# Cross attention of layer 0: scores over 64 channels at a time, masked query copies on POOL

**Profile.** How to read it: one execution, slowest core, us unless ns; L and a number is a source line. 1 busy time by engine, 2 the same in 40 slices (tenths; PEclk the granted TensorE clock), 3 DMA queues, 4 the chain that set the end, 5 groups by cost and what they waited for, 6 DMA issues and landing times. The chain is left out here.

```text
span 1297.4 us, 34332 instructions; the slowest of 8 cores (1273.4 to 1297.4 us)
## 1 busy us (share of the span) xinstructions
PE 1071.7 (83%) x14970; PEld 677.4 (52%) x14970; DVE 989.5 (76%) x1465; ACT 655.7 (51%) x964; POOL 381.7 (29%) x301
## 2 busy tenths in 40 slices
PE   5789999988999889993899999976628997956577
PEld 3456666655666666662444444434415665624464
DVE  3998888846788788875776479989973696979764
ACT  2555555565565566542222279879932553423221
POOL 1465555532324433442000022214620011114420
PEclk9898888888889899876799999996758997977589
DMA  6111111130122211101210033262428368411100
GB/s 150 50 51 50 51 50 34 49 101 19 48 74 67 74 58 44 37 19 50 58 41 9 1 106 96 93 185 97 154 58 240 101 200 224 136 27 53 53 11 17
DMA packets 55441, 98.50 MB, mean 76 GB/s; under 512 B 14492, under 2 KB 17660, under 8 KB 53916
## 3 DMA queue, kind: packets, MB, share of 16 engines
q1 hardware_dynamic: 55292, 96.31, 25.3%
HBM read 75.58 MB, written 20.71 MB: 74 GB/s over the span
## 5 line engine op out<-in xcount | busy, mean ns | idle before, releaser
L1836 PE MATMUL f0g_ps_w<-f0x_xqT,f0u_wgu 128*128 128x512 f16 (+1 forms) x1056 | 233.3, 381 | 6.1 <-ACT f0g_up L1898 4.7
L1836 PEld LDWEIGHTS f0g_ps_w<-f0x_xqT,f0u_wgu 128*128 128x128 f16 (+1 forms) x1056 | 105.6, 101 | 129.1 <-ACT f0g_up L1898 7.7
L1457 POOL TENSOR_TENSOR a_pr<-a_pr,a_cross_rs 128x1024 f32<-128x1024 f32 x32 | 60.5, 1910 | 152.2 <-DVE a_cross_rs L1322 152.2
L2115 POOL TENSOR_SCALAR f_inner<-f0g_gate_count,f0g_gate_par 128x512 f32<-128x512 uint16 (+1 forms) x44 | 33.7, 767 | 216.0 <-ACT f0g_gate_count L1888 216.0
L1154 ACT ACTIVATE a_pr<-a_sc 128x1024 f32<-128x1024 f32 x32 | 33.8, 1058 | 108.2 <-DVE a_sc L1312 108.0
L941 PEld LDWEIGHTS a_ps_s<-a_kp,a_full 32*64 32x64 f32 x4096 | 73.6, 148 | 26.4 <-issue 26.2
L941 PE MATMUL a_ps_s<-a_kp,a_full 32*64 32x32 f32 x4096 | 78.6, 231 | 8.6 <-issue 8.6
L825 PE MATMUL a_ps_qkv<-a_w_all,f0w_wd 128*128 128x256 f16 (+1 forms) x384 | 79.6, 368 | 7.1 <-DVE f0w_wd L57 7.1
L1308 DVE TENSOR_REDUCE a_cross_mx<-a_ps_s 128x32 f32<-128x1024 f32 x32 | 39.1, 1222 | 45.7 <-PE a_ps_s L941 45.6
L1877 ACT ACTIVATE f_inner<-f0g_ps_w 128x512 f32<-128x512 f32 (+1 forms) x44 | 26.2, 597 | 90.9 <-PE f0g_ps_w L1836 90.9
L2001 DVE TENSOR_REDUCE f0g_gate_ends<-f_inner 128x1 f32<-128x512 f32 (+1 forms) x44 | 30.1, 684 | 46.0 <-ACT f_inner L1877 45.8
(11 more groups left out here) (338 smaller groups left out, 2688.1 us busy)
## 6 DMA issues: line engine op xcount, KB each, us to landing
up_scratch<-f0g_up SPq DMA_DIRECT2D x40, 256.0 KB, 2.8
f0x_xqT<-up_scratch SPq DMA_DIRECT2D x10, 1024.0 KB, 4.8
x_after<-a_xn SPq DMA_DIRECT2D x32, 256.0 KB, 2.2
h_stage<-in_latent_q SPq DMA_DIRECT2D x8, 1024.0 KB, 9.0
h_stage<-in_latent_o SPq DMA_DIRECT2D x8, 1024.0 KB, 8.5
a_xt<-in_x SPq DMA_DIRECT2D x16, 256.0 KB, 3.5
a_xt<-x_after SPq DMA_DIRECT2D x16, 256.0 KB, 2.8
f0u_xg<-x_after SPq DMA_DIRECT2D x16, 256.0 KB, 2.9
```

What stands on the lines that cost most here:

```text
L1457: nc.gpsimd.tensor_tensor(part, part, cross.per_row(cross.rs, g).unsqueeze(2).broadcast_to([P, 2 * cross.SLOTS, cross.SPAN]), ALU.mult).th ...
L1836: mm = pe.matmul(ps_w[0:r, bank, :], wgu[:, a, m, c, it * P:it * P + r], xqT[:, g, b, c, :], start=(c, a, b) == products[0], stop=(c, a, b ...
```

**Timings so far.**

- measured time, median of 3 runs: 1298.52 us (1293.37 to 1374.95)
- profiled execution, span of its slowest core: 1297.4 us (cores from 1273.4)
- whole span: PE, DVE, ACT, POOL busy: 1071.7, 989.5, 655.7, 381.7 us
- stage of the cross attention on core 4: about 284 to 576 us
- granted PE clock, mean over that stage: 0.88

**Task.**

```python
def _L0_xattn_ref(x, cond, Wq, bq, Wk, bk, Wv, bv, Wo, bo):
    HEADS, WINDOW = 8, 16
    B, C, T = x.shape                       # 32, 64, 512
    q, k, v = (pointwise convolutions of x, cond, cond)     # [B, 64, 512]
    k, v = (padded by 8 on the left, 7 on the right)
    idx = jnp.arange(T)[:, None] + jnp.arange(W)[None, :]
    k_win = k[:, :, idx].reshape(B, H, hd, T, W)
    ...
    dots = jnp.einsum('bhdt,bhdtw->bhtw', qh, k_win) * scale
    attn = jax.nn.softmax(dots, axis=-1)
    out = jnp.einsum('bhtw,bhdtw->bhdt', attn, v_win)
    return _pointwise(Wo, bo, out)
```

**Patch.** The masked query copies become eight, one for each head of a sequence, in one buffer instead of two. ACT copies the projected query out of PSUM once, with its bias, and POOL multiplies it with eight masks. A score matmul now runs over the 64 channels of a sequence and gives eight heads times 16 queries: 128 output rows. The slots are dealt out differently (blocks 2n + g of sequence e go to 2g + e), and the matmuls with the values read the turned probabilities accordingly.

```diff
-        n = 2 * NBLK * QH * W
-        self.q = at_wide[:, 0:n].rearrange("p (t n h a) -> p t n h a", t=2, n=NBLK, h=QH)
+        n = NBLK * self.H * W
+        self.q = at_wide[:, 0:n].rearrange("p (n h a) -> p n h a", n=NBLK, h=self.H)
...
                     for n in range(cross.SLOTS):
-                        for u in range(2):
-                            for r in (2 * g, 2 * g + 1):
-                                at, part = cross.W * (2 * n + u), slice(32 * r, 32 * r + 32)
-                                mm = pe.matmul(cross.ps_s[64 * u:64 * u + 64, r, n, :], cross.q[part, turn % 2, 2 * n + u, :, :].rearrange("p h a -> p (h a)"),
-                                               cross.kp[part, turn % 2, at:at + cross.SPAN], start=False, stop=n == cross.SLOTS - 1)
+                        for e in range(2):
+                            at, part = cross.W * (2 * n + g), slice(64 * e, 64 * e + 64)
+                            mm = pe.matmul(cross.ps_s[:, 2 * g + e, n, :], cross.q[part, 2 * n + g, :, :].rearrange("p h a -> p (h a)"),
+                                           cross.kp[part, turn % 2, at:at + cross.SPAN], start=False, stop=n == cross.SLOTS - 1)
...
-                                               cross.vT[part, turn % 2, u, c, 32 * r:32 * r + 32], cross.pT(turn)[part, r, c, 64 * u:64 * u + 64],
+                                               cross.vT[part, turn % 2, u, c, 32 * r:32 * r + 32],
+                                               cross.pT(turn)[part, 2 * u + r // 2, c, 64 * (r % 2):64 * (r % 2) + 64],
...
                 def keep_q(turn):
                     act.wait_ge(cross.q_done, turn)
-                    if turn > 2:
-                        act.wait_ge(cross.scored, 2 * (turn - 2))
-                    for h in range(cross.QH):
-                        ins = nc.scalar.activation(cross.q[:, turn % 2, :, h, :], cross.bank("q", turn).rearrange("p (n a) -> p n a", a=cross.W), ACT.Identity, bias=cross.q_bias[:, h:h + 1],
-                                                   scale=cross.head_mask[:, h:h + 1])
-                    ins.then_inc(cross.q_ready, 1)
+                    if turn > 1:
+                        act.wait_ge(cross.q_ready, turn - 1)
+                    nc.scalar.activation(cross.q_plain[:, :], cross.bank("q", turn), ACT.Identity, bias=cross.bias[:, 0:1]).then_inc(cross.q_kept, 1)
...
+                def spread_q(turn):
+
+                    pool.wait_ge(cross.q_kept, turn)
+                    if turn > 1:
+                        pool.wait_ge(cross.scored, 2 * (turn - 1))
+                    for h in range(cross.H):
+                        ins = nc.gpsimd.tensor_scalar(cross.q[:, :, h, :], cross.q_plain[:, :].rearrange("p (n a) -> p n a", a=cross.W),
+                                                      cross.head_mask8[:, h:h + 1], 1.0, ALU.mult, ALU.mult)
+                    ins.then_inc(cross.q_ready, 1)
...
+                    if t == NT - 1:
+                        pool.wait_ge(cross.consts, cross.N_CONST)
+                        spread_q(1)
                 norm.root_and_shift(pool, NT, m_half)
+                spread_q(2)
                 cross_normalised(1)
                 for t in cross.TURNS[2:]:
                     if cross.real(t - 2):
                         norm.root_and_shift(pool, NT + t - 2, m_half)
+                    if cross.real(t + 2):
+                        spread_q(t + 2)
                     if cross.real(t + 1):
                         cross_normalised(t + 1)
```

More of the change, by code:

```diff
@@ L495 @@
     CR = 4
-    N_CONST = 16 * 4
+    N_CONST = 16 * 5
     TURNS = range(-1, NT + 3)
@@ L505, in __init__ @@
         self.head_mask = s.sb("head_mask", [P, QH])
-        self.q_bias = s.sb("q_bias", [P, QH])
+        self.head_mask8 = s.sb("head_mask8", [P, self.H])
+        self.q_plain = s.sb("q_plain", [P, D])
         self.wts = s.sb("wts", [P, 4, P])
@@ L535, in __init__ @@
         self.v_done = s.sem("v_done")
+        self.q_kept = s.sem("q_kept")
         self.q_ready = s.sem("q_ready")
@@ L560, in __init__ @@
                 self.order += [("block", blocks.banks_until(self.turned_piece(t)) + j) for j in range(blocks.banks(self.turned_piece(t)))]
-        self.emptied = {"q": (self.q_ready, 1, 0), "k": (self.k_ready, 1, 0), "v": (self.v_ready, 1, 0),
+        self.emptied = {"q": (self.q_kept, 1, 0), "k": (self.k_ready, 1, 0), "v": (self.v_ready, 1, 0),
                         "va": (self.vT_ready, 2, -1), "vb": (self.vT_ready, 2, 0), "y": (norm.y_ready, 1, NT),
@@ L765, in _ @@
                 blocks.load(sp, 1)
-                for dst, src in ((cross.band[:, :], k["band"]), (cross.head_mask[:, :], k["head_mask"]),
+                for dst, src in ((cross.band[:, :], k["band"]), (cross.head_mask[:, :], k["head_mask"]), (cross.head_mask8[:, :], k["head_mask8"]),
                                  (cross.wts[:, :, :], w["wts"]), (cross.bias[:, :], w["bias"])):
@@ L1348, in prepare_cross @@
                     dve.wait_ge(cross.consts, cross.N_CONST)
-                    nc.vector.tensor_copy(cross.band16[:, :], cross.band[:, :])
-                    nc.vector.tensor_scalar(cross.q_bias[:, :], cross.head_mask[:, :], cross.bias[:, 0:1], None, ALU.mult).then_inc(cross.tables, 1)
+                    nc.vector.tensor_copy(cross.band16[:, :], cross.band[:, :]).then_inc(cross.tables, 1)
                     nc.vector.memset(cross.kp[:, :, :], 0.0)
@@ L3267, in constants @@
         "head_mask": ((p % 32 // 8)[:, None] == np.arange(4)[None, :]).astype(np.float32),
+        "head_mask8": ((p % 64 // 8)[:, None] == np.arange(8)[None, :]).astype(np.float32),
     }
```

**Effect.** The kernel now needs 8.0% more time.

| | before | changed |
|---|---|---|
| measured time, median | 1295.94 us (4 runs, 1293.3 to 1374.95) | 1403.84 us (4 runs, 1396.37 to 1415.49) |
| ratio to the kernel before, 95% interval | | 1.0797 [1.0717, 1.0878] |
| profiled execution, span of its slowest core | 1297.4 us | 1394.5 us |
| stage of the cross attention | 284 to 576 us, 292 us | 284 to 678 us, 394 us |

A forecast was written before the change was run, and what follows sets the result against it. The prediction took TensorE to bound the cross attention's stage and summed 38 us for the scores, minus 8 for issue, minus 6 for ScalarE, plus 3 for POOL: 27 us slower, 1325 us, between 1275 and 1365.

The forecast's parts named there:

- the term for TensorE, 38 us: Score matmuls of the cross attention: a half goes from 2.7 to 3.9 us, so 32 halves add 38 us.
- A score instruction of 69 ns at worst, 3.9 us a half: New score matmuls: 138 ns a wide load, two tiles in parallel, 69 ns each; 4.4 us a half, lowered to 3.9.
- TensorE gains 1.2 us a half, 38 us in 32 halves: Score matmuls: TensorE's time grows 1.2 us a half against the old 2.7 us, 38 us over 32 halves.
- Every other PE group at its old length: PE work in the cross attention outside the scores: unstated; the sum has no term for any growth.
- Fewer instructions save an estimated 8 us of idle time: Score matmuls, 64 instead of 128 a half: part of the idle time put down to issue goes, 8 us saved.
- 6 us back from ScalarE's fewer query copies: ScalarE gives up three of four query copies of 773 ns, freeing a projection bank sooner: 6 us saved.
- 3 us lost to POOL's copies in the first turns: POOL's eight query copies are not hidden in the first turns and cost about 3 us there.
- Later turns: After the first turns, POOL's eight copies, 6.2 us a turn, hide in a 10.5 us gap between scores.
- The other side: Loads overlap streaming better: 30 ns a matmul, 1.9 us a half, TensorE sheds 25 us, about 1272 us; faster by over 2%: 0.19.

**Why the prediction was wrong.**

The prediction gave 1325 us, between 1275 and 1365, and gave slower by over 2% the largest chance, 0.48; the time is 1403.84. The direction was right, and so was the engine that sets the pace, TensorE. The step that failed is the term for TensorE, 38 us: it set a full-clock cost of the new score matmuls against an average of the old ones, and it had no term at all for the granted clock, neither for the scores nor for the PE work around them. A half below is one of the two groups of score matmuls in a turn, 32 in the 16 turns: 128 instructions before, 64 now.

**The main cause.** Each score matmul now loads 128 columns of float32 weights into one of two tiles, where it loaded 64 into one of four. At full clock a half goes from 2.07 to 3.76 us, and with 32 streamed columns against each of these wider loads the granted clock of the stage falls from 0.88 to 0.71, for the scores and for most of the PE work around them. With each matmul cut into two of 64 columns, and all else of the change kept, the kernel took 1.0037 times the time before [0.9992, 1.0082]. With four times the streamed columns against the same loads, it took 1.0315 times [1.0280, 1.0350], at a clock of 0.95 in the stage, where the change on the same chip took 1.0806 [1.0725, 1.0886]. So of about 105 us that the change costs there (0.0806 x 1298.52), 62.9 come back when PE streams more. That part is the clock; the other 41 us or so are nearly all the loads, as that kernel's scores are still busy for 132.6 us, against 87.2 us of busy and idle time before. The split is approximate: 0.95 is above the 0.88 of the kernel before, so 62.9 us is probably more than the clock cost, and counted at full clock the longer halves make 32 x (3.76 - 2.07) = 54 us. Each of the two is about half of the loss.

**A score instruction of 69 ns at worst, 3.9 us a half: near.** At full clock a half is 3.76 us for 64 instructions, or 58.8 ns each, 117.5 ns for a load in each of two tiles. The 69 ns came from a measured row and gave 4.4 us; the step from there to 3.9 us was an estimate worked out from no row, so that it came so close is in part luck. The Trainium skill, "TensorE: Matmul & The Clock Gate", section "LDWEIGHTS (loading the stationary operand)", says that a load's time goes by its columns and not its rows, as P / 1.2 ns for P columns; for 128 columns an estimate by it is 107 ns. This case agrees that the rows do not matter, as 128 instructions on 64 x 64 tiles take the 2.07 us that they took on 32 x 64 ones, and at full clock it is a tenth above on the time.

**"TensorE gains 1.2 us a half, 38 us in 32 halves": wrong.** The halves averaged 149.5 / 32 = 4.67 us, 1.95 more than the 2.72 before, so 62.3 us. At full clock throughout they would have taken 32 x 3.76 = 120.3 us, 33.1 more than the 87.2 before (78.6 busy and 8.6 idle); the other 29.2 us are their own lower clock, at which a half takes 7.04 us. The 2.72 us were themselves an average that held idle time and stretches at half clock; at full clock it is 2.07 against 3.76, 1.69 us a half.

**Every other PE group at its old length: wrong.** It was never stated, but the sum had no term for it. Those groups went from 215.8 to 262.3 us of busy time with the same instructions, 46.5 us. The profile before had the warning: the clock was 0.88 over the stage and 0.59 between 408.10 and 411.30 us, behind a half of the scores.

**"Fewer instructions save an estimated 8 us of idle time": counted twice.** The 87.2 us that the new halves were compared with already held the 8.6 us of idle time. The instructions for the scores did halve and PE's idle time before them did fall to 0, but there was nothing further to subtract.

**6 us back from ScalarE's fewer query copies, 3 us lost to POOL's copies in the first turns: both mis-sized, and together of the wrong sign.** Before, the value projection waited 4.6 us for ScalarE's copies, and these waits are gone; but 3.8 of them were one wait in the first turns, up to 308.25 us. In the changed kernel PE waits 8.35 us for POOL in the first turns, up to 314.55 us, because POOL first waited until 308.26 us for a mean and variance from VectorE and then took 5.36 us for the copies. So these two terms cost some 4 us where 3 us were to be won. Later turns went as predicted: POOL's copies, busy for 101.4 / 16 = 6.3 us a turn, against 6.2 forecast, held PE up nowhere else. The same wait of 8.35 us is in the kernel with the matmuls cut in two, whose time is not resolved from the kernel before.

**The other side,** a score instruction at about 30 ns with two tiles and a half of 1.9 us, did not happen: it is 58.8 ns and 3.76 us.

**What to carry to other kernels.**

Count the columns of weights that a matmul loads for the columns that it streams, not the matmuls: here, halving the count and doubling the width of the loads halved the number of tiles that load side by side, and for 32 streamed columns this took a half of a turn's scores from 2.07 to 3.76 us at full clock. Try cutting a wide, load-bound matmul into two column halves if the tiles allow it: same result, twice the instructions, and here the loss was gone (1.0037 [0.9992, 1.0082]). When a change makes TensorE load more and stream less, put a term in the sum for its clock, with the neighbours in the stage priced at half clock as the other bound: here that term was about half of the loss. And compare like with like: a cost read at full clock does not go against an average over both levels.

**What the runs showed of the hardware.**

- Four times the streamed columns against unchanged weight loads made a kernel 62.9 us faster (1404.8 to 1341.86 us). The granted clock of the stage is what differs: 0.71 to 0.75 over the cores of the changed kernel's trace against 0.95 to 0.96, while the score halves at full clock were 3.76 and 3.84 us.
- PE's busy share says little of its clock: 379.07 of 394 us busy at 0.71, 302.58 of 328 us at 0.95. Nor does that of its weight loads: 71% of the stage in the first, 72% in the second.
- At half clock the 64 x 128 halves take 7.04 us for 3.76, 1.87 times as long, and the narrow ones of the kernel before take 3.64 (at 286.15 us, clock 0.50) for 2.07, 1.76 times. Both are less than double; why is not shown. The 16.2 ns between narrow ones (2.07 us for 128) were not studied further.
- Tiles of 64 x 64 run as fast as tiles of 32 x 64 in the order used here: 2.07 us for 128 instructions in both. In each case a half uses two row positions and two column positions.
